# Places at which edge terms are turned in the second sum stage, distinct rows for padded sources, and four places for gathered rows in attention

## The edit

The tile at which chunk n is turned is no longer the larger of 10 + 4n and 31 + 2n, but is counted from the quad whose turn on GpSimd gathers it: 33, 34, 37, 38, 41, 42, ... 53, 54, 57 in place of 31, 33, 35, ... 51, 54, 58. The sources of the padded edges become an iota over distinct nodes in place of zeros. Attention has four places for a group's indices and gathered rows, with one more group admitted ahead (the counts of `s_i` and `s_ms` are raised by one). Four tiles of 60 x 128 share one tile `SCR` with `ADT`, and thirteen tiles that are last used ahead of attention are released with the other early tiles; two matmuls by a single one read it from `ident` in place of `ones`.

```diff
@@ -290,6 +290,7 @@
             iob = sb("iob", [P, P], BF16, at)
             dcol = sb("dcol", [P, N_BLK], F32, at)
             padt = sb("padt", [P, P], I32, at)
+            pads = sb("pads", [P, P], I32, at)
             first_i = sb("first_i", [P, KC], I32, at)
             key_i = sb("key_i", [P, 2, KC], I32, at)
             key_b = sb("key_b", [P, 2, KC], BF16, at)
...
@@ -376,8 +377,9 @@
                     if t == 6:
                         sp.dma_start(src_pad[0:N_EDGES].rearrange("(a b) -> a b", a=400),
                                      src.rearrange("(a b) -> a b", a=400)).then_inc(s_zt, 16)
+                        sp.wait_ge(s_io, 4)
                         sp.dma_start(src_pad[N_EDGES:].rearrange("(a b) -> a b", b=tail_cols),
-                                     zr[0:tail_rows, 0:tail_cols].bitcast(I32)).then_inc(s_zt, 16)
+                                     pads[0:tail_rows, 0:tail_cols]).then_inc(s_zt, 16)
                     if t == 7:
                         sp.dma_start(s_tab[0:NOV * P].rearrange("(t p) q -> t (p q)", p=P), zr[0:NOV, :]
                                      ).then_inc(s_zt, 16)
...
@@ -405,6 +407,9 @@
                 pool.iota(dcol[:], pattern=[[P, N_BLK]], base=0, channel_multiplier=1,
                           allow_small_or_imprecise_dtypes=True).then_inc(s_io, 1)
                 pool.memset(zr, 0.0).then_inc(s_io, 1)
+
+                pool.iota(pads[:, 0:tail_cols], pattern=[[(N_NODES - tail_rows) // tail_cols, tail_cols]], base=0,
+                          channel_multiplier=1).then_inc(s_io, 1)
                 rows = dst_pad.rearrange("(r e) -> r e", e=P)
                 pool.wait_ge(s_dp, 32)
                 pool.wait_ge(s_t1, 1)
...
@@ -1362,7 +1367,10 @@
             columns = [6 + 4 * n for n in range(KC)]
 
             at_tile = [i for i in range(NSL) if not any(i == ends[q] + 1 for q in range(NQ))][:E_REST]
-            turns = [max(10 + 4 * n, at_tile[-1] + 5 + 2 * n) for n in range(KC)]
+
+
+            FIRST_Q = (at_tile[-1] + 1 - NOV) // QUAD + 2
+            turns = [ends[FIRST_Q + n // 2 - 2] + 5 + n % 2 for n in range(KC)]
             assert turns[-1] < NSL
             LAST_I = NSL - 1
...
@@ -1423,8 +1431,6 @@
                         pool.indirect_dma_start(rows3[:, n % 2, m, :], None, tab_, bass.IndirectOffsetOnAxis(
                             ap=eki[:, n % 2, k:k + 1], axis=1)).then_inc(s_gg[n % 2], 16)
 
-
-                FIRST_Q = (at_tile[-1] + 1 - NOV) // QUAD + 2
                 assert 2 * (NQ - FIRST_Q) >= KC
                 beta(0)
                 for n in range(3):
...
@@ -1842,8 +1848,8 @@
             R = J * HEADS
             UN = 12
             assert N_GRP % UN == 0
+            s_g = [sem(f"a_g{u}", at, gathers=True) for u in range(4)]
             s_i = sem("a_i", at)
-            s_g = [sem(f"a_g{u}", at, gathers=True) for u in range(3)]
             s_o = sem("a_o", at)
             s_m = sem("a_m", at)
             s_c = sem("a_c", at)
...
@@ -1877,11 +1883,12 @@
             s_ad = sem("a_ad", at)
             s_ae = sem("a_ae", at)
             AD = sb("AD", [P, HEADS, NK], F32, at)
-            ADT = sb("ADT", [NB, HEADS, P], F32, at)
+            SCR = sb("SCR", [R, 4, P], F32, at)
+            ADT = SCR[0:NB]
             ADG = sb("ADG", [P, J, HEADS], F32, at)
             own = sem("a_own", at)
-            idx = sb("idx", [P, 3, J], I32, at)
-            G = sb("G", [P, 3, J, XW], F32, at)
+            idx = sb("idx", [P, 4, J], I32, at)
+            G = sb("G", [P, 4, J, XW], F32, at)
             OH = sb("OH", [P, 4, J, P], F32, at)
             OHT = sb("OHT", [P, J, P], F32, at)
             MSG = sb("MSG", [P, 2, J, MW], F32, at)
...
@@ -1890,10 +1897,7 @@
             DL = sb("DL", [P, HEADS, J], F32, at)
             KT = sb("KT", [R, P], F32, at)
             MS = sb("MS", [R, P + 1], F32, at)
-            FS = sb("FS", [R, P], F32, at)
-            LS = sb("LS", [R, P], F32, at)
-            FW = sb("FW", [R, P], F32, at)
-            CM = sb("CM", [R, P], F32, at)
+            FS, LS, FW, CM = (SCR[:, n] for n in range(4))
             rows = sb("rows", [1, 2, HEADS, J], F32, at)
             wa = sb("wa", [1, HEADS, J], F32, at)
             wb = sb("wb", [1, HEADS, J], F32, at)
...
@@ -1951,8 +1955,8 @@
                     hold(pool, s_ms, g + 1)
                     for j in range(END if left == 0 else J):
                         pool.indirect_dma_start(
-                            G[:, u % 3, j, :], None, x_tab, bass.IndirectOffsetOnAxis(
-                                ap=idx[:, u % 3, j:j + 1], axis=0)).then_inc(s_g[u % 3], 16)
+                            G[:, u % 4, j, :], None, x_tab, bass.IndirectOffsetOnAxis(
+                                ap=idx[:, u % 4, j:j + 1], axis=0)).then_inc(s_g[u % 4], 16)
                 steps(pool, step)
 
             @block.scalar
...
@@ -1973,10 +1977,10 @@
                         act.copy(OHT[:, 4 * n:4 * n + w, :].rearrange("p a b -> p (a b)"), pt[:, n % 2, 0:w * P]
                                  ).then_inc(s_te, 1)
 
-                for n in range(2):
+                for n in range(3):
                     act.copy(idx[:, n, :], SRC[:, n * J:(n + 1) * J]).then_inc(s_i, 1)
                 act.wait_ge(s_at, 1)
-                act.copy(ADT[:].rearrange("b h p -> b (h p)"), pt[0:NB, 0, :]).then_inc(s_ac, 1)
+                act.copy(ADT.rearrange("b h p -> b (h p)"), pt[0:NB, 0, :]).then_inc(s_ac, 1)
                 for n in range(HEADS * CQ):
                     act.wait_ge(s_ad, n + 1)
                     act.copy(AD[:, n // CQ, (n % CQ) * CW:(n % CQ + 1) * CW], pu[:, n % 2, 0:CW]).then_inc(s_ae, 1)
...
@@ -1986,9 +1990,12 @@
                 act.wait_ge(s_ael, 16)
 
                 def step(i, u, g, left):
-                    act.copy(ws[:], WHOLE[:, bass.ds(g * J, J)])
+                    weights = act.copy(ws[:], WHOLE[:, bass.ds(g * J, J)])
+                    if left is not None and left < 3:
+                        weights.then_inc(s_i, 1)
                     act.wait_ge(s_l, g + 1)
-                    act.copy(idx[:, (u + 2) % 3, :], SRC[:, bass.ds((g + 2) * J, J)]).then_inc(s_i, 1)
+                    if left is None or left >= 3:
+                        act.copy(idx[:, (u + 3) % 4, :], SRC[:, bass.ds((g + 3) * J, J)]).then_inc(s_i, 1)
                     if left != 0:
                         keys(g + 1)
                         turned(g + 1)
...
@@ -2070,18 +2077,18 @@
                     if left != 0:
                         turn_one_hot(g + 1, u + 1, range(1, NF))
                     pe.wait_ge(s_mp, g + 1)
-                    pe.wait_ge(s_ms, g + 3)
+                    pe.wait_ge(s_ms, g + 4)
                     sums(g - 1, u - 1, (0, 1, 2))
 
                     pe.wait_ge(s_cc, g + 1)
-                    pe.matmul(pc[0:R, 128:129], cin[:].rearrange("o h j -> o (h j)"), ones[0:1, 0:1],
+                    pe.matmul(pc[0:R, 128:129], cin[:].rearrange("o h j -> o (h j)"), ident[0:1, 0:1],
                               start=True, stop=True)
-                    pe.matmul(pc[0:R, 129:130], cbk[:].rearrange("o h j -> o (h j)"), ones[0:1, 0:1],
+                    pe.matmul(pc[0:R, 129:130], cbk[:].rearrange("o h j -> o (h j)"), ident[0:1, 0:1],
                               start=True, stop=True).then_inc(s_col, 1)
                     if left != 0:
                         spread(g + 1, range(4))
                     hold(pe, s_r, g + 1)
-                    pe.transpose(pc[:, 192:192 + R], CM[:], ident[0:R, 0:R]).then_inc(s_rt, 1)
+                    pe.transpose(pc[:, 192:192 + R], CM, ident[0:R, 0:R]).then_inc(s_rt, 1)
                     if left != 0:
                         spread(g + 1, range(4, J - 1))
                     pe.wait_ge(s_fm, g + 1)
...
@@ -2091,7 +2098,7 @@
                     sums(g - 1, u - 1, (3,))
                 steps(pe, step)
                 sums(N_GRP - 2, UN - 2, (4,))
-                pe.wait_ge(s_ms, N_GRP + 3)
+                pe.wait_ge(s_ms, N_GRP + 4)
                 pe.wait_ge(s_mp, N_GRP + 1)
                 sums(N_GRP - 1, UN - 1, range(END // TRI))
...
@@ -2105,15 +2112,15 @@
                 def messages(g, u, n=J):
                     dve.wait_ge(s_p, g + 2)
                     dve.tensor_tensor(MSG[:, u % 2, 0:n, 0:XW].rearrange(x_l, h=HEADS)[:, :, :, 0:C_HEAD],
-                                      G[:, u % 3, 0:n].rearrange(x_l, h=HEADS)[:, :, :, 0:C_HEAD],
+                                      G[:, u % 4, 0:n].rearrange(x_l, h=HEADS)[:, :, :, 0:C_HEAD],
                                       jh(PR)[:, 0:n, :, None].to_broadcast([P, n, HEADS, C_HEAD]),
                                       ALU.mult).then_inc(s_ms, 1)
 
                 def masks(g):
                     dve.wait_ge(s_kc, g + 1)
                     dve.tensor_tensor(MS[:, 1:P], KT[:, 0:P - 1], KT[:, 1:P], ALU.subtract)
```

(35 more changed lines are left out.)

## The program it belongs to

```python
def reference(x, src, dst, edge_attr_16, ...):
    h = relu(layernorm(x))
    # layer 0, SAGE: mean over neighbours, twice
    ...
    h = jax.nn.relu(_sage_conv(x, src, dst, W1l, W1r, b1))
    h = _sage_conv(h, src, dst, W2l, W2r, b2)
    # _sage_conv: segment_sum(h[src], dst) / max(cnt, 1) @ W_l.T + h @ W_r.T + b
    ...
    # layer 1, attention, 4 heads, with a self loop at every node
    x_l = (x @ W).reshape(N, H, C)
    logits = leaky_relu(a_src[src_all] + a_dst[dst_all] + a_edge, 0.2)
    m = segment_max(logits, dst_all)
    p = exp(logits - m[dst_all])
    alpha = p / segment_sum(p, dst_all)[dst_all]
    out = segment_sum(alpha * x_l[src_all], dst_all) + bias
```

## The kernel as it stood

| | before |
|---|---|
| median of 3 runs | 3752.34 us (3748.39 to 3753.52) |
| the profiled execution | 3750.91 us, span 3749.1 us |
| mean granted TensorE clock | 0.79 of full speed |
| TensorE busy (matmul) | 3030.7 us, 81% |
| VectorE busy | 2629.1 us, 70% |
| GpSimd busy | 1913.7 us, 51% |
| ScalarE busy | 1004.9 us, 27% |
| DMA | 381.10 MB, mean 102 GB/s |
| VectorE waiting for gathered rows in attention (L2189), 108 groups | 361.8 us |

### Its profile

How to read it: one execution, slowest core, us unless ns; L and a number is a source line. 1 busy time by engine, 2 the same in 40 slices (tenths; PEclk the granted TensorE clock), 3 DMA queues, 4 the chain that set the end, 5 groups by cost and what they waited for, 6 DMA issues and landing times. The chain is left out here.

```text
span 3749.1 us, 66671 instructions
## 1 busy us (share of the span) xinstructions
PE 3030.7 (81%) x21816; PEld 2418.3 (65%) x21816; DVE 2629.1 (70%) x7481; ACT 1004.9 (27%) x2325; POOL 1913.7 (51%) x1959
## 2 busy tenths in 40 slices
PE   5799889999998977879777777777777777777773
PEld 5567656777765544558666666666666666666663
DVE  4789999995687533458666666766666666666666
ACT  4455545664200011122222222222222222212220
POOL 5520111521003222237777777777777777777771
PEclk7799999999999988977666666666666666666665
DMA  5233334652277666732222222222222222222235
GB/s 167 93 132 152 124 119 143 166 168 105 85 231 220 204 185 180 207 113 55 55 56 54 55 55 55 55 55 56 55 55 55 55 56 55 55 55 55 55 53 115
DMA packets 148300, 381.10 MB, mean 102 GB/s; under 512 B 39094, under 2 KB 83054, under 8 KB 139618
## 3 DMA queue, kind: packets, MB, share of 16 engines
q0 software_dynamic: 61360, 127.21, 17.4%
q1 hardware_dynamic: 48694, 222.47, 16.4%
q10 hardware_dynamic: 37916, 27.15, 2.4%
HBM read 258.39 MB, written 119.89 MB: 101 GB/s over the span
## 5 line engine op out<-in xcount | busy, mean ns | idle before, releaser
L1953 POOL DMA_INDIRECT G<-x_tab,idx x1611 | 1531.0, 950 | 509.3 <-issue 494.2
L2039 PE MATMUL pu<-MSG,OH 128*128 128x140 f32 x3282 | 629.1, 354 | 0.6 <-DVE ACC L2133 0.6
L2133 DVE TENSOR_TENSOR ACC<-pu,ACC 128x140 f32 x1641 | 485.5, 296 | 136.7 <-PE pu L2039 89.2
L911 PE MATMUL psR<-SPL,AE 128*128 128x384 bf16 x3038 | 566.6, 327 | 0.0
L2039 PEld LDWEIGHTS pu<-MSG,OH 128*128 128x128 f32 x3282 | 562.7, 248 | 3.5 <-issue 1.1
L1635 PE MATMUL psR<-SPL,AE 128*128 128x384 bf16 x3038 | 520.6, 332 | 2.7 <-PEq L213 2.3
L1973 ACT COPY OHT<-pt 128x512 f32<-128x512 f32 (+1 forms) x432 | 236.6, 558 | 990.2 <-PE pt L2015 989.7
L878 ACT CAST AE<-psA 128x784 bf16<-128x784 f32 x496 | 398.2, 813 | 331.7 <-PE psA L901 331.1
L2028 PE MATMUL px<-ADG,OHT 128*128 128x4 f32 x3240 | 464.6, 270 | 0.0
L2028 PEld LDWEIGHTS px<-ADG,OHT 128*128 128x128 f32 x3240 | 436.6, 212 | 10.4
L1635 PEld LDWEIGHTS psR<-SPL,AE 128*128 128x128 bf16 x3038 | 300.9, 100 | 201.7 <-issue 16.8
(11 more groups left out here) (411 smaller groups left out, 3368.6 us busy)
## 6 DMA issues: line engine op xcount, KB each, us to landing
a_tab<-AE SPq DMA_DIRECT2D x62, 1568.0 KB, 5.5
AE<-a_tab SPq DMA_DIRECT2D x60, 800.0 KB, 5.4
AE<-a_tab SPq DMA_DIRECT2D x60, 768.0 KB, 5.4
G<-x_tab,idx POOLq DMA_INDIRECT x1611
at_in<-in_edge_attr SPq DMA_DIRECT2D x26, 250.0 KB
room<-in_edge_attr ACTq DMA_DIRECT2D x24, 250.0 KB
x_tab<-H ACTq DMA_DIRECT2D x13, 264.0 KB, 4.0
x_keep<-X ACTq DMA_DIRECT2D x13, 256.0 KB, 2.7
```

Of the source, the lines that this page charges most:

```text
L911: mm = pe.matmul(psR[:, i % 2, 0:3 * D], A[i % 2][:, h, :], SPL[:, h].rearrange("p s f -> p (s f)"), start=(h == 0), stop=(h == N_BLK - 1))
L1953: pool.indirect_dma_start(G[:, u % 3, j, :], None, x_tab, bass.IndirectOffsetOnAxis(ap=idx[:, u % 3, j:j + 1], axis=0)).then_inc(s_g[u % 3 ...
L2039: mm = pe.matmul(pu[:, k[0], k[1]:k[1] + MW], OH[:, u % 4, j, :], MSG[:, u % 2, j, :], start=True, stop=True)
L2133: dve.tensor_tensor(a, pu[:, k[0], k[1]:k[1] + MW][:, None, :], a, ALU.add).then_inc(s_c, 1)
```

## Forecast, written ahead of the run

TensorE was taken to bound the second sum stage and GpSimd's gathers attention; gains of 40 (sum stage), 4 (fourth place) and 6 us (distinct rows) made 50 us, so 3702 us; the stated forecast was 3704 us, in 3690 to 3726 us.

## Timing with the edit

The edit saved 1.6% of the run time.

The changed kernel takes 3693.64 us (median of 4 runs, 3688.44 to 3698.61) beside 3751.08 us for the kernel before (4 runs): ratio 0.9843, 95% interval 0.983 to 0.9855, so 54 to 64 us less. The profiled execution took 3698.61 us, its span is 3696.8 us.

The account below looks back on a forecast made before the run.

Parts of the forecast that it names:

- what sets the pace in each of the three places: TensorE paces the second sum stage, GpSimd's gathers pace attention, and the last group follows at VectorE's own pace.
- two terms of opposite sign: Second sum stage: 55.5 us of TensorE stops for edge terms go, 15 us of new waits for ScalarE come.
- the turns of odd chunks will wait for ScalarE's copy of the turn before: Second sum stage: odd turns, about 1413.2, need a copy ending at 1415.73; new wait 2.5 us, six times, 15 us.
- a stop costs its own length: Second sum stage: TensorE's stops counted at their waiting alone, 55.5 us removed and 15 us added.
- The net, 40 us forecast: Second sum stage: 55.5 us of old waiting removed, 15 us of new waiting added, net 40 us gained.
- the loads of the adjacency tiles might pace the stage and absorb the gain: Sum stage: tile loads absorb the 55.5 us, new waits add 15 us, attention returns 10 us; 3757 us; slower 0.02.
- a fourth place for a group's gathered rows takes away one stop of 4.7 us only: Attention: GpSimd hardly waits, so only the stop ahead of the third group goes, some 4 us gained.
- distinct padded rows give 6 us: Last two groups of attention: VectorE's 9.89 us wait for rows falls towards the 3.4 us mean, some 6 us gained.

## Looking back

### Why the prediction was right, and which terms were off

The forecast was 3704 us, in 3690 to 3726 us, faster with a chance of 0.95; the kernel takes 3693.64 us. It was right on what sets the pace in each of the three places, and wrong on what a stop of TensorE costs. That error sits in two terms of opposite sign that nearly cancelled, so part of the close result is luck. The gain of about 57 us was undersized by some 10.

**The main cause.** The gain comes from the second sum stage, where TensorE sets the pace. It stood still six times, 55.5 us in all, at a turn (transpose) of edge terms placed ahead of the landing of their gather. With the turns counted from the quad of tiles in which GpSimd gathers them these stops are gone, and the stretch from the stage's first matmul to attention's first gather fell from 648.7 to 606.5 us. With the new turns alone, and nothing else of the change, the stretch was 609.0 us and the kernel 3702.3 us against 3751.5 us.

**Step: the turns of odd chunks will wait for ScalarE's copy of the turn before, 2.5 us six times, 15 us.** The place and the reason were right, the size was low: 20.1 us in six waits of some 3.35 us. I took 9.2 us for a tile, half of a pair of tiles that also held other turns. So I put TensorE's arrival 10.7 us behind the sum that ends a quad; in the trace of the changed kernel it is 10.0 us (1391.24 behind 1381.22). The copy ended 13.2 us behind that sum in both kernels, as forecast.

**Step: a stop costs its own length.** This is the step that failed. The sum took away the 55.5 us of the old stops and added 15 us for the new ones, with nothing for what follows a stop. Both kinds of stop let the granted clock fall from 2.4 to 1.2 GHz, and TensorE restarts slowly. Behind an old stop of 9.45 us, 32 matmuls took 7.34 us that take 5.36 us where no stop stands ahead. Behind a new stop of 3.35 us, 20 matmuls took 5.09 us where they had taken 3.41 us ahead of it, so that this stop cost 5.0 us. One of the six new stops, as long as the others, left the clock at 2.4 GHz, and 22 matmuls behind it took 3.74 us in place of up to 5.42.

A kernel without either kind of stop gives the two prices. With the turns of odd chunks placed one more tile later the stage took 578.5 us, against 648.7 us before and 606.5 us with the change. So the old stops were worth 70.2 us and not 55.5, and the new ones cost 28.0 us and not 15. Of that 10.7 us is busy time of TensorE for the same matmuls, and the rest is waiting. The net, 40 us forecast and 42.2 us measured, came out close because the two errors nearly cancelled. That kernel took 3663.2 us, 30.4 us under the changed one.

That the clock follows TensorE's activity is what the Trainium skill says in "TensorE: Matmul & The Clock Gate", section "The HAM clock gate": the default state is the throttled one, and activity releases it. This trace agrees behind five of the six new stops; behind the one of 1391.2 to 1394.6 us 0.50 was granted, and 1.00 again by 1400 us.

**Step: the loads of the adjacency tiles might pace the stage and absorb the gain.** This was the forecast's strongest way to the other side, and it did not come. At 244 GB/s, with the later odd turns, TensorE was busy 99% of the time at full clock, above the 213 GB/s of the changed kernel.

**Step: a fourth place for a group's gathered rows takes away one stop of 4.7 us only, as GpSimd's issue of gathers sets the pace of attention.** Right as to the pace: first to last gather took 2025.1 us before, 2020.3 us after, at 1.26 and 1.25 us a gather, and alone the four places shortened that stretch by 4.0 us. But beside the new turns the stop was already down to 1.6 us with three places, so within the whole change the fourth place is worth little, about 1.3 us by the waits. By the times, 3693.6 us with the whole change and 3699.8 us with three places in it, its part is not resolved.

**Step: distinct padded rows give 6 us.** The mechanism was right and the size low: the stretch from the last gather to the last group's first sum fell by 8.7 us, and alone the distinct rows took the kernel from 3751.5 to 3741.3 us. I counted only the longest wait against the mean of all. The forecast put the padded rows into the last two groups. But the DMA engines' share had risen to 0.52 when the last gathers of the group before those were issued, and that group was late too, 5.42 in place of some 3.4 us, which makes another 2 us. Reading one row is what slows them: with all 1,611 gathers from one row the kernel took 4368.2 us, 1.64 us a gather, with the DMA engines full.

**What stays open.** The three parts measured alone gave 49, 10 and 9 us, 68 in sum, and together 57. Some 3 us of that is the stop in GpSimd's gathers that the turns and the fourth place both remove; the rest lies within the intervals of 8 to 13 us that these differences have. The profiled execution of the changed kernel was its slowest of four, and its trace accounts for 52.3 us, so where the other 5 us lie is not known. Nor is it known why one stop in six left the clock alone.

### What to carry to other kernels

Where engines work through fixed orders, place a consumer by the event that feeds it (here the quad in which the gather is issued), not by a count of tiles, and check the next thing it needs as well: here the copy of the turn before, for which one tile more was worth another 28 us in the stage. Price a stop of TensorE inside a busy stream at its length plus the slow restart, here 5.0 us for one of 3.35. More buffers do not help an engine that hardly waits, and padding should not point at one row: a small share of such gathers is felt where they come last.

### What the runs showed of the hardware

- A stop of 3.35 us of TensorE was followed by three windows of 2 us with 0.83, 0.50 and 0.82 of the full clock granted, and by 1.7 us of lost matmul time. Of six stops of this length five were followed by slow matmuls, and one was not (22 matmuls in 3.74 us, 1.00 granted throughout). A stop of 9.45 us in the kernel before lost 2.0 us in the same way (32 matmuls in 7.34 us, where they take 5.36 without a stop).
- Gathers of 128 rows of 528 bytes that all read one row of DRAM were served at 41 to 42 GB/s with the DMA engines full, 1.64 us for each gather, while distinct rows went at 55 GB/s with the engines a quarter busy, there paced by GpSimd's 1.25 us for each. With all sources on one row the kernel took 4368 us. Why the single row is slower, at the memory or on the way to it, the runs do not tell.
